# Later units for ScalarE's softplus passes, and an earlier one for a convolution copy, in a selective-scan kernel

## The edit

Four entries of the table `PREP` and one beside them move. `act_xs` of block 2 (the copy of its convolution out of PSUM, with the bias) goes from unit 63 of the step before (-1) to its unit 62 (-2). `abs` and `exp` of block 3 go from units 33 and 34 to 35 and 36, those of block 4 from 40 and 41 to 41 and 42. `add_e` of the second pair of blocks, a DMA that GpSimd issues and that adds what `exp` left, goes from unit 42 to 43. The table holds for tiles 2 to 15; the number and kind of instructions stay as they are.

```diff
 PREP = dict(
...
-    keep_in=(-9, -3, 3, 9), act_xs=(-7, -1, 5, 11), silu_x=13,
+    keep_in=(-9, -3, 3, 9), act_xs=(-7, -2, 5, 11), silu_x=13,
...
-    pe_dt=((14, 15), (23, 24), (30, 31), (37, 38)), abs=(16, 26, 33, 40), exp=(17, 27, 34, 41),
+    pe_dt=((14, 15), (23, 24), (30, 31), (37, 38)), abs=(16, 26, 35, 41), exp=(17, 27, 36, 42),
...
-    ln=44, rest=((36, 37), (52, 53)), add_e=(30, 42), add_rest=(38, 54), add_ln=(44, 44), u=(48, 48, 60, 61),
+    ln=44, rest=((36, 37), (52, 53)), add_e=(30, 43), add_rest=(38, 54), add_ln=(44, 44), u=(48, 48, 60, 61),
```

## The computation

```python
xn = _rmsnorm(x, rms_w)
xs, res = jnp.split(xn @ W_in, 2, axis=-1)             # 512 channels each
xs = silu(depthwise_conv(xs, conv_w, 4 taps) + conv_b)
dt, Bm, Cm = jnp.split(xs @ W_x, [D_INNER, D_INNER + D_STATE], axis=-1)
dt = softplus(dt @ W_dt)
A = -jnp.exp(A_log)                                    # 512 x 16
h = exp(A * dt_t) * h + dt_t * Bm_t * xs_t             # over the tokens t
y_t = sum over 16 states of h * Cm_t
out = residual + (y * silu(res)) @ W_out
```

## Baseline

| | before |
|---|---|
| median of 3 runs | 2137.26 us (2135.37 to 2141.5) |
| profiled execution, its own time | 2135.28 us |
| its span | 2133.5 us |
| VectorE busy | 1845.6 us (87%) |
| GpSimd busy | 1807.7 us (85%) |
| TensorE busy (matmul) | 1658.1 us (78%) |
| ScalarE busy | 1388.6 us (65%) |
| VectorE idle ahead of scans | 92.9 us, of it put down to ScalarE's decays 76.8 us |

### Its profile

One profiled execution on the slowest core, in us unless ns is written; L12 is line 12 of the kernel. 1 busy time (PEld: TensorE's weight loads), 2 busy tenths in 40 slices (PEclk: granted clock), 3 DMA queues, 4 the chain that ended last, 5 costly groups with the idle time before them and its releaser, 6 DMA issues. The chain is left out here.

```text
span 2133.5 us, 23092 instructions
## 1 busy us (share of the span) xinstructions
PE 1658.1 (78%) x5588; PEld 645.0 (30%) x5588; DVE 1845.6 (87%) x2055; ACT 1388.6 (65%) x2629; POOL 1807.7 (85%) x700
## 2 busy tenths in 40 slices
PE   7877979797888889787888897878788885552790
PEld 3322323232322323232323232323232231211790
DVE  6478999999999999999999999999999999998221
ACT  2565677778686868677877777777868685542121
POOL 4385999999999989898989999999999998960556
PEclk9888979898998989898989898989899895656895
DMA  6773366675666675747474756666566656328742
GB/s 231 162 196 85 94 145 158 140 163 132 157 145 148 143 165 115 183 111 174 111 174 115 160 135 148 150 140 163 129 157 143 142 140 158 89 71 295 235 86 64
DMA packets 202065, 312.12 MB, mean 146 GB/s; under 512 B 31680, under 2 KB 99010, under 8 KB 201952
## 3 DMA queue, kind: packets, MB, share of 16 engines
q1 hardware_dynamic: 181424, 247.65, 45.0%
q0 software_dynamic: 19888, 62.32, 14.9%
q10 hardware_dynamic: 640, 1.05, 0.2%
HBM read 85.24 MB, written 39.60 MB: 59 GB/s over the span
## 5 line engine op out<-in xcount | busy, mean ns | idle before, releaser
L1116 DVE TENSOR_TENSOR_SCAN room<-pa,carry,room 128x512 f32<-128x512 f32 x1024 | 1239.4, 1262 | 92.9 <-ACT pa L959 76.8
L1330 POOL TENSOR_TENSOR room<-room 128x2048 f32<-128x2048 f32 x256 | 1181.4, 4627 | 130.3 <-ACT carry L952 130.2
L959 ACT ACTIVATE pa<-room,neg_a 128x512 f32<-128x512 f32 x1024 | 696.5, 688 | 322.2 <-DVE room L1116 318.8
L589 PE MATMUL py<-room,blk 128*32 128x512 f32 x2048 | 343.6, 744 | 160.3 <-DVE gate L1122 94.0
L1102 DVE TENSOR_TENSOR room<-room,pb 128x2048 f32<-128x2048 f32 x176 | 397.7, 2260 | 0.0
L1323 POOL TENSOR_TENSOR room<-room,b_rep 128x2048 f32<-128x2048 f32 x80 | 365.7, 4571 | 7.0 <-DVE room L1116 5.0
L653 PE MATMUL pp<-xs,w_dtx 128*128 128x512 f32 x512 | 248.2, 619 | 14.9 <-DVE du L1042 7.1
L617 PE MATMUL pp<-xsp,w_conv 128*128 128x512 f32 x512 | 242.5, 607 | 6.2 <-ACT xsp L812 6.2
L609 PE MATMUL pp<-xnt,w_in 128*128 128x512 f32 x256 | 168.6, 795 | 79.8 <-ACT xs L819 62.0
L662 PE MATMUL pb<-bc,sel_b 32*128 32x512 f32 x256 | 180.0, 789 | 63.2 <-DVE room L1102 63.2
L589 PEld LDWEIGHTS py<-room,blk 128*32 128x32 f32 x2048 | 45.0, 118 | 358.8 <-issue 210.5
(11 more groups left out here) (190 smaller groups left out, 1796.4 us busy)
## 6 DMA issues: line engine op xcount, KB each, us to landing
room<-du SPq DMA_DIRECT2D x1016, 128.0 KB, 2.4
du<-du POOLq DMA_DIRECT2D x56, 512.0 KB, 5.9
room<-in_L_ffn_w_dram SPq DMA_DIRECT2D x39, 512.0 KB, 7.0
room<-bc_scratch SPq DMA_DIRECT2D x64, 256.0 KB, 4.9
du<-late POOLq DMA_DIRECT2D x28, 512.0 KB, 5.6
combine_scratch<-zeros SPq DMA_DIRECT2D x16, 520.0 KB, 10.4
xt<-in_L_attn_x_dram SPq DMA_DIRECT2D x16, 512.0 KB, 3.6
b_rep<-bc_scratch SPq DMA_DIRECT2D x64, 128.0 KB, 4.7
```

The source lines that it names most:

```text
L589: mm = pe.matmul(py[32 * j:32 * j + 32, :], blk[:], h[:, quad % 4, j, :], start=(g == 0), stop=(g == 3), tile_position=(0, 32 * j))
L959: act.activation(pa[:, decay_bank(t), :], rep[:, c % 2, t % 4, 0, :], ACT.Exp, scale=neg_a[:, a_column(t):a_column(t) + 1]).then_inc(s_exp, 1)
L1116: v.tensor_tensor_scan(h[:, quad % 4, t % 4, :], pa[:, decay_bank(t), :], bq[:, quad % 2, t % 4, :], carry[:, par, t:t + 1], ALU.mult, ALU ...
L1330: pool.tensor_tensor(h[:, quad % 4], h[:, quad % 4], c_rep[:, par, quad % 4, :].unsqueeze(1).broadcast_to((P, 4, T)), ALU.mult).then_inc(s ...
```

## Expected

VectorE's scans were taken to set the pace in the middle tiles, with waits for decays and input products. Fourteen tiles times 1.2 us before unit 36 gave 17 us off 2137: 2120 us predicted, range 2108 to 2130.

## On the chip

The edit saved 0.64% of the run time.

The kernel after takes 2124.03 us (median of 5 runs, 2123.22 to 2126.68) against 2137.46 us before (5 runs beside them). The ratio is 0.9936, with a 95% interval of 0.9922 to 0.9951, so it is faster by 0.64%, 13.4 us.

What follows compares the result with a forecast made beforehand.

Steps and rivals of the forecast that it cites:

- The place: Units 33 to 36: with block 3's pass in unit 35, decays of units 36 and 37 precede ScalarE's 3.50 us TensorE wait.
- The part that does not come back: Before unit 36: GpSimd's quad 9 product still holds scan 36, so about 1.2 us of the 2.62 us wait is gained.
- Fourteen tiles: The unit 36 gain of 1.2 us counted in all fourteen tiles that use the table: 17 us off 2137.
- The copy: Block 2's 0.67 us copy out of unit 63 may shorten the 1.53 us wait at unit 2; nothing counted.
- Block 4: Pass moved to units 41 and 42: decay 44 ends near 1085 for a scan near 1087, so no new wait.

## Review

### Why the prediction was right in direction, and where its sum missed

The cause of the measured gain: ScalarE works strictly in order, and with the softplus pass of block 3 (`abs` and `exp`) in unit 35 in place of 33 it no longer holds back scan 36, the first of quad 9, when TensorE comes late with that block's product. In the step looked at VectorE's wait before scan 36 went from 2.62 to 1.59 us. Scan 36 also waits for GpSimd's input product of quad 9; it came 5.67 to 6.12 us behind the start of that product in 11 of 14 steps before, and 4.77 to 4.96 us in all 14 after. Moving block 3's pass alone gave 2128.44 us against 2138.92, and 4.79 to 4.91 us in all 14 steps, also in the 8 in which TensorE was late. TensorE was late because its clock had fallen to half: in the kernel before with one product of TensorE made twice to fill its idle time, the clock stayed at 1.00, the product came in time in all 14 steps, and the kernel took 2122.43 us against 2137.42.

- **The place.** The forecast said that ScalarE's wait for TensorE in unit 33 holds the decay of unit 36 behind it, and that in unit 35 it no longer would. That held. The Trainium skill (TensorE: Matmul & The Clock Gate, Architectural detail) says that the queues of ScalarE and VectorE are strictly first in, first out; the trace agrees, with a decay made only behind a 3.50 us wait.
- **The part that does not come back.** The forecast said that GpSimd's product of quad 9 would then hold scan 36, and that not all of 2.62 us returns. That held: GpSimd ended the 1.59 us that were left, and with half of that product left out the wait was gone. The forecast took 1.2 us per tile; it was 1.04 us, scan 36 coming 4.84 us behind the start of the product in place of 5.88. The product ends by its row at 1066.72 + 4.76 = 1071.48, and the forecast had set its end at 1071.3 and scan 36 at 1071.4.
- **Fourteen tiles.** This step failed. One step was read and multiplied by 14, but the gain was there only where TensorE was late, in 11 of the 14 steps of the profiled kernel before. In the other 3 scan 36 came 4.87 to 4.93 us behind the start of its product, as early as in the kernel after. So 11 x 1.04 = 11 us, and not 14 x 1.2 = 17 us, is what the moved pass is worth in that execution, and the stretches up to scan 36 took 11.0 us less. The count changes between executions: with block 4's pass alone moved, at 2137.46 us, it was 13 of 14. Behind scan 36 the kernel after took 3.0 us more in its 14 steps. That 11 us lies so near the 11.8 us between the two profiled spans is in part luck, as 3.8 us of these lie ahead of and behind the 14 steps. The medians differ by 13.4 us (10.5 to 16.7 by the interval).
- **Why TensorE was late.** The forecast took the late product as given. In the 11 steps TensorE's sums of the states behind an idle 2.7 to 2.8 us took 1.9 us at a granted clock of 0.50 to 0.53 (1.2 GHz), in two early steps 1.06 and 1.07 us at 1.00 (2.4 GHz) behind the same idle time. The Trainium skill (the same page, What's actually happening) says that the low clock is the default state and that activity lifts it; the trace agrees in that the clock was 0.50 behind the idle time and 1.00 again in block 3's product, and that it stayed up in all 14 steps where four more matmuls had cut the idle time to 0.4 to 1.1 us. What makes one step fall and another not, with the same idle time, the traces do not tell.
- **The copy.** The forecast counted nothing for it, as what VectorE wins earlier is waited out at the product of quad 9. Alone it gave 2130.87 us against 2138.92, by a way that the forecast did not have: TensorE's clock fell less often ahead of block 3's product, and ScalarE held scan 36 back in 7 steps, not 11. These 4 steps are worth some 4 of the 8 us; where the rest comes from, and why the clock fell less often, is not shown. Within the change the copy adds little at scan 36, as the moved pass has made that scan independent of the clock.
- **Block 4.** The forecast said no new wait from the fuller units 41 and 42. Alone this part made none, 2137.46 against 2138.92 us. With the whole change 0.2 us appeared before unit 40 in 4 of the 5 steps in which the clock fell: there ScalarE waits in unit 35 for a gate product of TensorE, block 3's pass follows, and both delay the decays behind them.

### What to carry to other kernels

Where an in-order engine serves a critical scan and also waits for a slower partner, put the work that the scan needs first ahead of the wait, and look in the timeline for who would end the wait next: when that engine is done bounds the gain. Before multiplying the gain of one step by the number of steps, read the same wait in several of them. When a partner on TensorE is late, look at its granted clock; a short idle time upstream can be the cause, and here filling it with matmuls for nothing gained as much as moving the waiter (15.0 and 13.4 us).

### What was not expected of the hardware

Four extra matmuls per tile made the kernel before 15 us faster (2122.43 against 2137.42 us): 2.0 us of useless work in an idle 2.8 us kept the clock up and saved some 1.4 us of matmul time behind it, and the scans wait on that. The same idle time ended at full clock in two steps and at half clock in eleven. Cutting 2.2 us from the GpSimd product on which scan 36 waited 0.6 to 1.8 us in every step gained only 5 us in all, since other waits opened before the scans of units 39 and 40: up to scan 36 the 14 steps became 15.3 us shorter, behind it 11.7 us longer.
